# One reordering pass over a fused attention and feed-forward kernel: prologue, PSUM banks, stores and tail

## The chip, the cores and the metric

The kernel runs on the 8 NeuronCores of one Trainium2 chip. Each core works on its own two batch rows and nothing is exchanged between cores. The metric is the device time of the slowest core, in microseconds (us). The engines are named as the profile names them: PE (TensorE matmul; PEld is its weight load), DVE (VectorE), ACT (ScalarE), POOL (GpSimd) and SP (SyncE, which issues all DMAs of this kernel).

## The reference, cut to what matters

The input x is 16 x 1024 x 256 in f32, so a core has 2 x 1024 tokens of 256 features.

```
xn = layernorm(x)                                  # over the 256 features
ct_q, ct_kv = xn@Wd_q + b, xn@Wd_kv + b            # 256 -> 128
query = ct_q@Wu_q + b + rope(ct_q@Wq_r + b)        # 16 heads of 16
key   = ct_kv@Wu_k + b + rope(xn@Wk_r + b)
value = ct_kv@Wu_v + b
s = softmax(query key^T / sqrt(272)) value @ Wo + b
t(w)  = sign(w) * (|w| > 0.5*mean|w|)              # ternary weights
rms(a) = a / (sqrt(mean(a*a)) + 1e-8)
h = gelu(rms(xn) @ t(w_up)^T)                      # 256 -> 1024
g = silu(rms(h) @ t(w_down)^T)                     # 1024 -> 256
out = x + s * g
```

## The kernel before, in words

The program has two parts with a barrier between them; a third part, an exact path for values out of range, is only entered when a flag asks for it. Each engine's instruction list is written out by hand in the order in which it runs, and engines wait for each other through semaphores. So an instruction that waits holds up everything behind it on its engine.

**Part 1, `project`,** goes over four blocks of 512 tokens (`m` or `n` = 0 to 3, two for each batch row). A block is worked on in eight slots `f`, one for each 128 hidden features: PE multiplies `up(m, f)` (y, the normalised and rms-scaled x in two f16 halves, by the ternary up weights), ACT's `hidden` takes the gelu in PSUM (line 761), its square and an f16 copy (line 780), DVE's `lower_hidden` (line 897) takes the rest of the f16 split and by that frees the bank, and PE later runs `down` (line 574). Between these stand the query, key and value projections of block m and, from slot 4 on, the first steps of block m+1, so that the blocks overlap: `transpose_xn`, `compress` (ct_q and ct_kv), `q_angles`, `transpose_y`, `k_angles`. In the loop `first_slots(m)` is slots 0 to 3 and `second_slots(m)` slots 4 to 7; block 3 has `last_slots`, with sampled score maxima in the gaps.

The normalising factors come from DVE's `statistics` (bn_stats, bn_aggr) and POOL's `factors` (lines 1049 to 1063): an addition, a power of -1/2, and then a chain of small steps up to `ln_shift`, each of which signals `ln_step`. `normalise` on ACT (line 699) writes xn. In block 0 `scale_first_block` on DVE writes y, in the others `scale_for_hidden` on ACT.

PSUM has eight banks. `shared` serves the first dummy products and the weight sums, `HIDDEN` (two banks) the up products in turn, `PAIR` (three in turn) every projection and transpose, and `DOWN` (two) the down products. A planner, `order` with `pair_uses`, names for each use the bank and its previous user, and PE's `claim` waits until that user has been read.

The weights are rounded to ternary form on the chip: ACT sums |w| (`sum_sizes`), PE totals it (`total_sizes`), DVE forms limits (`limits_of`), a comparison (`negative_weights`, line 861) and the rounded f16 weights (`round_weights`, line 867). For w_up this stands before the loop, for w_down in the first slots of block 0.

PE begins with `WARM_START` = 18 dummy products of a tile of ones (line 659; an f32 product leaves two rows in the trace), before the transposes of the first xn.

SP's list has the loads, then for each block `stores(n)`: the full, high and low parts of q and k to DRAM. The next block but one writes the same SBUF tiles, so `with_angles(n, ...)` on DVE (line 918) waits for the `full` stores of block n-1. After `stores(1)` come `load_group` for all four head groups of batch row 0 (12 DMAs of 64 KB each, line 124), then `stores(2)` and `stores(3)`.

**Part 2, `attend`,** goes over 8 groups of 4 heads in 16 steps each: PE multiplies scores (line 1498), ACT takes the exponential of 1024 columns (line 1586, 256 times), PE multiplies by the values and a column of ones (line 1456), which gives the denominators. The output projection runs in pieces in between. After the last group `finish` on PE and `normalise_last` on DVE handle the last 512 tokens: the denominators are turned to columns by PE (line 1539), inverted, widened (line 1642), spread by PE (line 1547) and multiplied (line 1651), and PE makes the last four output tiles (line 1559). `gate_pair` on DVE (line 1667) multiplies a pair of output tiles by the gate, POOL adds pairs 0, 2 and 4 to the residual (line 1767), DVE adds pair 6 (line 1736), and SP stores each pair. `find_out_of_range` and PE's last total make the flag for the exact path.

The lines that set block 0's bank order and the position of the operand loads are:

```
PAIR = [2, 3, 4]
DOWN = [5, 6]
...
order.append((u, PAIR[turn % 3]))
...
for g in range(NG):
    sc.load_group(sp, 0, g)
stores(2)
stores(3)
```

## Time and profile before

| | |
|---|---|
| median of 3 runs (430.13, 430.76, 454.02) | 430.76 us |
| the profiled execution's own time | 433.15 us |
| its span on the slowest core (core 4); the other cores | 430.8 us; 423.8 to 428.3 us |
| busy share of the span: PE, ACT, DVE, POOL | 90%, 80%, 47%, 27% |
| projections, until the first score products | 0 to 168.0 us |
| attention, until the last exponential | 168.0 to 415.2 us |
| tail | to 430.8 us |
| mean granted TensorE clock, core 4; all cores | 0.959; 0.959 to 0.971 |

A run is one launch on all eight cores; the span is from a core's first to its last instruction, and the execution's own time lies 2.35 us above the span of its slowest core. In a timeline, a row is one instruction or several of one line merged: start, duration from the first start to the last end, engine, line, operation and tiles; the square bracket at its end says how long the engine was idle before it and what ended that. The granted clock is a share of TensorE's full speed.

### The profile page before, as it was taken

To read this page: it belongs to the slowest core of one execution; us is meant where nothing else is said; L and a number is where in the kernel's file an instruction comes from. 1 tells how busy PE (TensorE), PEld (TensorE's weight loads), DVE (VectorE), ACT (ScalarE), POOL (GpSimd) and SP (SyncE) were. 2 spreads that over 40 slices of the span, in tenths; PEclk is the share of its full clock that TensorE was granted. 3 is DMA by queue.
4 is the path that set the end of the run, shared out by engine and by line. 5 is a ranking of instruction groups with operands and counts; after the bars stand their busy time and mean duration, and the time that the engine had idled before them with its cause. 6 is when DMAs were issued, how large, how long until landed. Compare 5 with 4: busy or idle time off the path is not lost.

```text
span 430.8 us, 6549 instructions; the slowest of 8 cores (423.8 to 430.8 us)
## 1 busy us (share of the span) xinstructions
PE 388.1 (90%) x2454; PEld 149.0 (35%) x2454; DVE 201.7 (47%) x322; ACT 344.3 (80%) x433; POOL 118.3 (27%) x109
## 2 busy tenths in 40 slices
PE   6896799999979987999888889999999999999982
PEld 6443356656546562211111112222222222223332
DVE  2686885896575760122000271201661243664674
ACT  1557667867735665899999999999999999999950
POOL 7046873974932912000071000000000080000012
PEclk9598899999999995999999999999999999999998
DMA  7824303256822302000511402203204405003103
GB/s 198 263 96 131 115 2 117 80 121 127 191 53 91 107 5 36 15 2 2 115 36 23 102 0 50 75 0 53 73 2 88 134 2 146 2 0 51 26 0 106
DMA packets 24439, 30.53 MB, mean 71 GB/s; under 512 B 5104, under 2 KB 17200, under 8 KB 24400
## 3 DMA queue, kind: packets, MB, share of 16 engines
q1 hardware_dynamic: 24400, 30.04, 27.4%
q8 instruction: 21, 0.34, 0.3%
q14 instruction: 18, 0.15, 0.1%
HBM read 15.50 MB, written 10.55 MB: 60 GB/s over the span
## 4 chain that ended last, share of the span: by engine, by line
PE 34%; ACT 21%; issue 3%; DVE 2%; DVEq 0%
ACT probs L1586 21%; PE sums L1456 18%; PE scores L1498 8%; PE shared L1472 5%; PE sums L1504 1%; PE shared L168 1%; DVE raw L1609 1%; PE scores L1559 0%; DVE gated_bias L1642 0%; DVE x_r L1736 0%; PE scores L1547 0%; PE scores L1525 0%; PE shared L1539 0%; DVE probs L1667 0%; DVE rden_t L1640 0%
## 5 line engine op out<-in xcount | busy, mean ns | idle before, releaser
L1586 ACT ACTIVATE probs<-scores 128x1024 f32<-128x1024 f32 x256 | 240.8, 1066 | 6.9 <-PE scores L1498 4.6
L1456 PE MATMUL sums<-probs,v_ones 128*32 128x512 f32 x1024 | 136.4, 604 | 15.4 <-ACT probs L1586 13.1
L1498 PE MATMUL scores<-stack_q,stack_k 49*128 49x512 f16 x512 | 80.7, 384 | 2.8 <-PEq L229 2.8
L1756 POOL TENSOR_TENSOR gated_bias<-gate_s,bo_s 128x1024 f32<-128x1024 f32 x4 | 9.6, 2401 | 169.9 <-DMA x_r<-in_x 169.5
L761 ACT ACTIVATE bank<-bank 128x512 f32<-128x512 f32 x32 | 18.8, 588 | 37.2 <-PE bank L510 37.2
L1609 DVE COPY raw<-sums 128x512 f32<-128x512 f32 x16 | 11.1, 692 | 75.5 <-PE sums L1456 75.5
L1456 PEld LDWEIGHTS sums<-probs,v_ones 128*32 128x32 f32 x1024 | 20.5, 107 | 74.3 <-ACT probs L1586 73.2
L1498 PEld LDWEIGHTS scores<-stack_q,stack_k 49*128 49x128 f16 x512 | 16.2, 94 | 70.5 <-ACT probs L1586 55.0
L1680 DVE TENSOR_TENSOR gated<-shared,gate_s 128x256 f32<-128x256 f32 x28 | 11.8, 421 | 58.1 <-PE shared L1472 58.1
L510 PE MATMUL bank<-xT,pack 128*128 128x512 f32 x64 | 34.4, 674 | 4.2 <-DVE v_ones L943 2.2
L574 PE MATMUL bank<-wdn_t,h_parts 128*128 128x256 f16 x256 | 32.7, 273 | 1.6 <-DVE h_parts L897 1.6
L510 PE MATMUL bank<-yT,wup_t 128*128 128x512 f16 x128 | 33.5, 384 | 0.0
L1472 PEld LDWEIGHTS shared<-wo_s,o 128*128 128x128 f32 (+1 forms) x112 | 16.6, 187 | 47.0 <-issue 42.8
L574 PEld LDWEIGHTS bank<-wdn_t,h_parts 128*128 128x128 f16 x256 | 24.9, 98 | 14.9 <-issue 9.1
L1631 DVE RECIPROCAL den_s<-den_s 128x256 f32<-128x256 f32 (+1 forms) x16 | 28.0, 1752 | 0.6
L1472 PE MATMUL shared<-wo_s,o 128*128 128x128 f32 (+1 forms) x112 | 27.3, 326 | 0.0
L897 DVE TENSOR_TENSOR h_parts<-bank,h_parts 128x512 f16<-128x512 f32 x32 | 22.0, 687 | 8.5 <-ACT h_parts L780 7.7
L510 PE MATMUL bank<-ct,pack 128*128 128x512 f32 x48 | 24.5, 599 | 0.2 <-DVE rot_q L927 0.2
L1767 POOL TENSOR_TENSOR x_r<-x_r,probs 128x512 f32<-128x512 f32 x3 | 3.8, 1265 | 67.1 <-DVE probs L1667 67.1
L510 PEld LDWEIGHTS bank<-xT,pack 128*128 128x128 f32 x64 | 13.0, 215 | 17.3 <-issue 15.3
L780 ACT CAST h_parts<-bank 128x512 f16<-128x512 f32 x32 | 18.5, 579 | 0.0
L510 PEld LDWEIGHTS bank<-yT,wup_t 128*128 128x128 f16 x128 | 12.6, 100 | 16.8 <-issue 8.5
(133 smaller groups left out, 424.8 us busy)
## 6 DMA issues: line engine op xcount, KB each, us to landing
stack_q<-q_halves SPq DMA_DIRECT2D x48, 64.0 KB, 2.2
stack_k<-k_halves SPq DMA_DIRECT2D x48, 64.0 KB, 2.2
q_full<-rot_q SPq DMA_DIRECT2D x4, 512.0 KB, 4.0
k_full<-rot_k SPq DMA_DIRECT2D x4, 512.0 KB, 5.2
x_r<-in_x SPq DMA_DIRECT2D x4, 512.0 KB, 5.0
out<-x_r SPq DMA_DIRECT2D x8, 256.0 KB, 2.8
den_s<-raw SPq DMA_DIRECT2D x28, 64.0 KB, 2.3
o<-raw SPq DMA_DIRECT2D x28, 64.0 KB, 2.3
```

The source lines that it names most:

```text
L510: last = nc.tensor.matmul(out, w, m, start=(j == 0), stop=(j == len(pairs) - 1))
L574: last = nc.tensor.matmul(out, h_parts[:, i, f, t * P:(t + 1) * P], c["wdn"][:, f], start=(f == 0 and i == 0 and t % 2 == 0), stop=(f == K ...
L761: nc.scalar.activation(h, h, ACT.Gelu).then_inc(gelu_done, 1)
L780: nc.scalar.copy(h_parts[:, 0, f], h).then_inc(hhi_ready, 1)
L897: nc.vector.tensor_tensor(h_parts[:, 1, f], region("up", m, f), h_parts[:, 0, f], ALU.subtract).then_inc(rd["up"], 1)
L1456: last = nc.tensor.matmul(sums[32 * j:32 * j + 32], v_ones[:, b, s % KT, g * GH + j], probs[:, s % 2, j], start=(s % KT == 0), stop=(s % K ...
L1472: mm = nc.tensor.matmul(projected[:, columns], o[rows, k, t * P:(t + 1) * P], wo_s[rows, k, columns], start=True, stop=True)
L1498: mm = nc.tensor.matmul(scores[:, slot(G, s, i), r], sc.stack["k"][rows, g, col, s % KT * P:(s % KT + 1) * P], sc.stack["q"][rows, g, col, ...
L1586: nc.scalar.activation(probs[:, n % 2, 2 * i:2 * i + 2], scores[:, (2 * n + i) % RING], ACT.Exp, scale=SCORE_SCALE).then_inc(exp_done, 1)
L1609: nc.vector.tensor_copy(raw[:, G % 2, half * BT:(half + 1) * BT], sums[:]).then_inc(evacuated, 1)
L1631: nc.vector.reciprocal(den[rows, k, at], den[rows, k, at]).then_inc(rden_ready, 1)
L1680: nc.vector.tensor_tensor(to, projected, gate[:, b, t // NT, t % NT], ALU.mult).then_inc(y_free, 1)
```

## The change

Five things are edited; the arithmetic stays the same but for the form of a few factors.

1. **Prologue.** `WARM_START` goes from 18 to 36. The factors of the first block move from POOL to DVE (`first_factors`) except for the power, and those of xn come ahead of those of y; a step is added (`LN_STEPS` 9). xn of the first block is made half by DVE (tiles 0 and 1), half by ACT (tiles 2 and 3). `upper_part(0)` goes ahead of `sum_sizes(0)` on ACT. `up(0, 0)` goes ahead of `k_angles(0, 1)` on PE, and `statistics(1)` in between `with_angles(0, 1)` and `with_angles(0, 2)` on DVE.
2. **Block 0.** On POOL `factors_of_xn(1)` goes ahead of `rotate(0, 1)`, and `factors_of_y(1)` behind it. On ACT `normalise(1)` goes behind `hidden(0, 2)` and `upper_heads(0, 1)`. On PE `values(0, ...)` come ahead of `transpose_xn(1)`, which moves to slot 3; on DVE `read_values`, `round_weights(1)` and `largest(0, 0)` come ahead of `read_xT(1, ...)`.
3. **Banks.** `PAIR` has four banks in turn, and `DOWN` is `shared` and bank 6. The eight dummy products at the end of part 1 write bank 1.
4. **Stores.** `stores(2)` stands between the operand loads of groups 0 and 1 and those of groups 2 and 3.
5. **Tail.** The flag's reductions and PE's last total move behind the last four output tiles, `gate_pair(0)` moves into `normalise_last` behind the widening of 1/den, and pairs 2 and 4 come before the flag's last step.

```
-    WARM_START = 18
+    WARM_START = 36
...
-    LN_STEPS = 8
+    LN_STEPS = 9
...
-    PAIR = [2, 3, 4]
-    DOWN = [5, 6]
+    PAIR = [2, 3, 4, 5]
+    DOWN = [shared, bank[6]]
...
+        if m == 0 and f in (2, 3):
+            return [("v", m, 0), ("v", m, 1)] if f == 2 else [("xT", n, 0), ("xT", n, 1)]
...
-        for g in range(NG):
+        for g in range(NG // 2):
             sc.load_group(sp, 0, g)
         stores(2)
+        for g in range(NG // 2, NG):
+            sc.load_group(sp, 0, g)
         stores(3)
...
             up(m, 2)
-            if m + 1 < N:
+            if m == 0:
+                values(0, 0)
+                values(0, 1)
+            elif m + 1 < N:
                 transpose_xn(m + 1)
...
             up(m, 3)
+            if m == 0:
+                transpose_xn(1)
+                return
...
+            pe.wait_ge(rd["up"], KF * N)
             for i in range(WARM_PRODUCTS):
-                nc.tensor.matmul(shared[:], c["wup"][:, 0, 0:P], c["wup"][:, 1, 0:BT], start=True, stop=True)
+                nc.tensor.matmul(bank[1][:], c["wup"][:, 0, 0:P], c["wup"][:, 1, 0:BT], start=True, stop=True)
...
         k_angles(0, 0)
+        up(0, 0)
         k_angles(0, 1)
...
+        def normalise_half_of_first_block():
+
+            act.wait_ge(ln_step, 4)
+            for t in range(NT // 2, NT):
+                nc.scalar.activation(xn[:, t], x_s[:, 0, t], ACT.Identity, scale=ln["scale"][:, 1, t:t + 1],
+                                     bias=ln["shift"][:, 1, t:t + 1]).then_inc(xn_ready, NT // 2)
...
             hidden(m, 1)
             upper_heads(m, 0)
+            hidden(m, 2)
+            upper_heads(m, 1)
             if m == 0:
                 normalise(1)
-            hidden(m, 2)
-            upper_heads(m, 1)
...
-        normalise(0)
+        normalise_half_of_first_block()
+        upper_part(0)
         sum_sizes(0, "wup")
-        upper_part(0)
...
+        def first_factors():
+
+            dve.wait_ge(mv_done, NT)
+            mean = mv[:, :, 0]
+            dve.wait_ge(halfs_filled, 6)
+            nc.vector.tensor_tensor(ln["var"][:], mv[:, :, 1].unsqueeze(1).broadcast_to([P, 2, NT]), c["ln_eps"][:],
+                                    ALU.add).then_inc(ln_step, 1)
+            nc.vector.tensor_tensor(ln["less"][:], mean, c["minus"][:], ALU.mult).then_inc(ln_step, 1)
+            dve.wait_ge(ln_step, 3)
+            nc.vector.tensor_tensor(ln["shift"][:, 1], ln["less"][:], ln["scale"][:, 1], ALU.mult).then_inc(ln_step, 1)
+            dve.wait_ge(ln_step, 4)
+            for t in range(NT // 2):
+                nc.vector.tensor_scalar(xn[:, t], x_s[:, 0, t], ln["scale"][:, 1, t:t + 1], ln["shift"][:, 1, t:t + 1],
+                                        ALU.mult, ALU.add).then_inc(first_xn_ready, 1)
...
+            if m == 0:
+                read_values(0, 0)
+                lower_hidden(0, 2)
+                read_values(0, 1)
+                round_weights(1, "wdn")
+                largest(0, 0)
+
+                read_xT(1, 0)
+                read_xT(1, 1)
+                lower_hidden(0, 3)
+                return
...
+            if m == 0:
+                factors_of_xn(1)
             rotate(m, 1)
             if m == 0:
-                factors(1)
+                factors_of_y(1)
...
-            if not exact:
-
-                pe.wait_ge(over_ready, 2)
-                nc.tensor.matmul(for_max[:, 0:2], ones[:], over[:], start=True, stop=True).then_inc(over_total, 1)
...
+            if not exact:
+
+                pe.wait_ge(over_ready, 2)
+                nc.tensor.matmul(for_max[:, 0:2], ones[:], over[:], start=True, stop=True).then_inc(over_total, 1)
...
-            nc.vector.tensor_reduce(den_max[:, B * KD * NCH:], turned, AX.X, ALU.max).then_inc(den_max_ready, 1)
-            if not exact:
-                find_out_of_range()
+            gate_pair(0)
             for chunk in range(HALF_CHUNKS):
...
+            nc.vector.tensor_reduce(den_max[:, B * KD * NCH:], turned, AX.X, ALU.max).then_inc(den_max_ready, 1)
+            if not exact:
+                find_out_of_range()
...
-            gate_pair(0)
             normalise_last()
+            gate_pair(2)
+            gate_pair(4)
             if not exact:
                 dve.wait_ge(over_total, 1)
...
-            for t in range(2, TILES, 2):
-
-                gate_pair(t)
             t = TILES - 2
+            gate_pair(t)
```

## Rows read from the trace of the kernel before

**Rows 1.** Stages on core 4: stretch, length, busy (instructions) by engine, clock, DMA share, GB/s.
```profile
72.03:103.23 31.20, 31.20 (x173) 19.43 (x172) 24.71 (x37) 23.46 (x42) 22.68 (x22) 1.00 0.47 119
103.23:137.41 34.18, 31.71 (x174) 19.29 (x172) 22.11 (x29) 19.63 (x34) 18.94 (x14) 1.00 0.46 111
168.00:415.30 247.30, 231.84 (x1664) 53.78 (x1664) 82.46 (x132) 240.75 (x256) 19.06 (x8) 0.99 0.20 45
```

**Rows 2.** Timeline of the prologue: start, duration, engine, line, operation, tiles, idle before.
```profile
1.06 6.97 PE L659 MATMUL shared<-ones_s 128*128 128x128 f32 x36 [1.06 <-DVE ones_s L1012]
...
6.37 1.65 POOL L1052 TENSOR_TENSOR ln_scale<-ln_var,halfs 128x8 f32<-128x8 f32 x1
...
10.44 2.08 ACT L699 ACTIVATE xn<-x_s,ln_shift,ln_scale 128x256 f32<-128x256 f32 x4 [8.20 <-POOL ln_shift L1063]
...
11.19 2.08 PE L494 MATMUL bank<-pack,xn 128*128 128x128 f32 x8 [3.16 <-ACT xn L699]
...
14.53 3.75 PE L510 MATMUL bank<-xT,pack 128*128 128x512 f32 x4 [1.26 <-DVE xT L886]
```

**Rows 3.** Stretches at the lower clock, core 4, same columns as in rows 1.
```profile
14.50:20.20 5.70, 5.67 (x8) 2.61 (x9) 2.82 (x5) 1.54 (x2) 0.00 (x0) 0.50 0.83 233
...
47.80:51.00 3.20, 3.20 (x4) 1.24 (x5) 3.20 (x6) 0.66 (x2) 3.20 (x2) 0.50 0.61 173
160.70:173.90 13.20, 10.40 (x26) 3.53 (x25) 1.31 (x5) 7.31 (x11) 2.23 (x3) 0.50 0.23 42
```

**Rows 4.** Timeline of block 0 on core 4.
```profile
27.12 1.27 POOL L1085 TENSOR_TENSOR rot_q<-rot_q 128x512 f32<-128x512 f32 x1 [16.71 <-DVE rot_q L918]
...
30.80 1.29 POOL L1086 TENSOR_TENSOR rot_k<-rot_k 128x512 f32<-128x512 f32 x1
...
34.21 0.74 DVE L927 SCALAR_TENSOR_TENSOR rot_k<-bank,pack,rot_k 128x512 f32<-128x512 f32 x1
...
34.79 1.65 POOL L1059 TENSOR_TENSOR ln_r<-ln_rmse,minus_one 128x4 f32<-128x4 f32 x1
...
35.12 1.29 DVE L861 TENSOR_SCALAR gate_s<-gate_s,minus_limit 128x2048 f32<-128x2048 f32 x1
...
41.94 3.87 DVE L867 SCALAR_TENSOR_TENSOR wdn_t<-gate_s,limit 128x2048 f16<-128x2048 f32 x1
...
43.62 4.17 POOL L1108 TENSOR_TENSOR low_k<-rot_k,high_k 128x1024 f16<-128x1024 f32 x1
43.70 1.88 PE L510 MATMUL bank<-xT,pack 128*128 128x512 f32 x4
...
45.73 1.21 DVE L934 TENSOR_REDUCE qk_max<-rot_q 128x1 f32<-128x1024 f32 x1
...
46.86 0.74 DVE L943 TENSOR_TENSOR v_ones<-bank,buv_s 128x256 f32<-128x256 f32 x2
...
47.75 3.62 PE L510 MATMUL bank<-xT,pack 128*128 128x512 f32 x4 [2.16 <-DVE v_ones L943]
...
51.20 1.04 PE L574 MATMUL bank<-wdn_t,h_parts 128*128 128x256 f16 x8
```

**Rows 5.** Timeline around the stores of block 2.
```profile
110.98 0.55 SPq L431 DMA_DIRECT2D q_full<-rot_q  x1
...
120.57 1.28 DVE L918 SCALAR_TENSOR_TENSOR rot_q<-bank,pack,angles 128x1024 f32<-128x1024 f32 x1 [7.24 <-DMA k_full<-rot_k]
```

**Rows 6.** Waits by pair, us, times, longest: core 1 at 95:135.
```profile
PE bank L510 <- DVE rot_q L918: 1.8, 1, 1.8
```

**Rows 7.** Waits in block 3, core 4, 137:168.
```profile
PEld bank L168 <- DVE maxima L175: 1.5, 3, 0.6
```

**Rows 8.** Timeline of the tail.
```profile
418.56 1.37 DVE L1642 COPY gated_bias<-rden_t 128x512 f32<-128x512 f32 x1
...
422.45 2.49 POOL L1767 TENSOR_TENSOR x_r<-x_r,probs 128x512 f32<-128x512 f32 x2 [2.80 <-DVE probs L1667]
...
424.17 1.31 DVE L1736 TENSOR_TENSOR x_r<-x_r,probs 128x512 f32<-128x512 f32 x1
```

More of the change, by code:

```diff
@@ L396, in project @@
             for u in pair_uses(m, f):
-                order.append((u, PAIR[turn % 3]))
+                order.append((u, PAIR[turn % len(PAIR)]))
                 turn += 1
-    order.append((("ss", N - 1, 0), PAIR[turn % 3]))
+    order.append((("ss", N - 1, 0), PAIR[turn % len(PAIR)]))
     bank_of, user_before = {}, {}
@@ L571, in down @@
             for t in range(NT):
-                out = bank[DOWN[t // 2]][:, t % 2 * D:(t % 2 + 1) * D]
+                out = DOWN[t // 2][:, t % 2 * D:(t % 2 + 1) * D]
                 for i in range(2):
@@ L1027, in _ @@
         dve.wait_ge(loaded["angles_loaded0"], 16 * len(sources["angles_loaded0"]))
-        for i in range(4):
+        for i in range(2):
+            with_angles(0, i)
+        statistics(1)
+        for i in range(2, 4):
             with_angles(0, i)
@@ L1136, in slots @@
             if n + 1 < N:
-                factors(n + 1)
+                factors_of_xn(n + 1)
+                factors_of_y(n + 1)
             diagonal_keys(m)
```

68 lines of the change are left out of this document (41 added, 27 removed).

## The prediction

> **What bounds the kernel now.** I read the stretches by stage first, then the timeline of each stage that the change touches, then waits and clock in it. Attention comes first because it is the largest: in its 247.3 us ACT is busy for 240.75 and PE for 231.84 [rows 1]. The change edits nothing there, so that stage moves as a whole and all that can be won lies before 168 us and after 415 us. Among the projections one block takes 31.20 us, and PE is busy in all of it: the steady pace is PE's work itself, and a fourth PAIR bank has no wait to remove there. The next block, with the same work, takes 34.18 us with PE busy for 31.71 [rows 1]. That difference, block 0 and the prologue are what there is to win.
>
> In the prologue the reader should see that PE's dummies end at 8.03 us, that the transposes then wait for ACT's xn (11.19), that xn waits for a chain on POOL whose power ended at 8.02 and whose last step at 10.44, and that from 14.50 to 20.20 PE works at a granted clock of 0.50, 1.2 of its 2.4 GHz: four products take 3.75 us [rows 2, 3] where the same kind takes 1.88 at full clock [rows 4]. In block 0, `compress(1, 0)` at 43.70 and `compress(1, 1)` at 47.75 are 2.16 us apart because the second waits for a bank that `read_values` has yet to free, and the second runs at half clock [rows 3, 4].
>
> **Prologue, step by step.** POOL's power keeps its place (the addition ahead of it moves to DVE, one small step for another), so it still ends at about 8.0. Behind it stood five small steps, 2.4 us to 10.44; one DVE step of some 0.2 to 0.3 is left, by the estimate that five took 2.4 with the second power among them. Four tiles on ACT took 2.08 [rows 2]; two take 1.04, with DVE on the other two. xn is complete at 8.3 + 1.1 = 9.4 instead of 12.5. But PE is not free: 18 dummies leave 36 rows and took 6.97 us [rows 2]; at full clock a row of 512 columns takes 1.88/4 = 0.47 at most, so one of 128 columns 0.11 to 0.12, and 36 more take about 3.9 us (7.0 if all ran as the first did). So PE comes free at 8.03 + 3.9 = 11.9, and the transposes start no earlier than now. They should take half of 2.08, as neither ACT nor the clock holds them: 12.95 instead of 13.27, and the first compress 0.3 earlier. The gain is the clock: if it stays up, the first four products cost 1.88 instead of 3.75 and part of the next four as well. I take 2.7 us, the two savings (0.3, 1.87) and half a microsecond of the second product; the bounds are 0.3 (half clock as now) and 3.6. `with_angles(0, ...)` and POOL's first rotation then move from 27.12 to 24.4. Edits with one answer: the sum of |w_up| now runs behind y's cast on ACT and is still ready before PE's first compress is done; `statistics(1)` takes its place earlier in DVE's list and delays the last two rotations by as much as it freed behind them; `up(0, 0)` only changes places with a product that nobody waits for. They cost and bring nothing by themselves.
>
> **Block 0.** Here POOL takes the gain back. `factors_of_xn(1)` (two small steps, a power of 1.65 [rows 2], a small step: 2.5 us) now stands between the rotations, so the last rotation still ends at 24.4 + 2.5 + 2.5 + 2.5 = 31.9, against 32.09 now [rows 4]. `with_rest(0, 7)` on DVE waits for it and comes at 32.1 instead of 34.21, 2.1 earlier. Behind it DVE has limits and comparison (34.21 to 36.41 now: 2.2), values, `lower_hidden(0, 2)`, values (0.7 each, from 0.74: 2.0), the rounding, `largest` (1.2) and two copies of xT (0.7 each, as the other reads of a whole bank: 1.4). The rounding took 3.87, and it ended 2.2 us after 43.62, where POOL's `lower_heads` for q ended; POOL's next one then took 4.17 [rows 4]. So the two wait for each other in whole instructions, 2.2 is the rounding's own price, and it will meet the same two POOL instructions; I take 1.7 of waiting (none to 3.9). The sum is 32.1 + 2.2 + 2.0 + 1.7 + 2.2 + 1.2 + 1.4 = 42.8, and `compress(1, 0)` starts at 42.9, only 0.8 earlier than now. What is late next is therefore xT, no longer xn. But `compress(1, 1)` follows at once. ACT's xn of block 1, though moved behind `hidden(0, 2)`, is done at about 36.5, so PE's last product before it, `up(0, 4)`, ends by 38 and PE has stood idle for about 5 us, longer than the 2.16 before 47.75; the clock should again be at half for some 3.2 us [rows 3]: four products at 0.85 and four at 0.43, plus 0.2 of latency, end at 48.2, where the first `down` now starts at 51.20 [rows 4]. That is 3.0 us. If the clock stays up and the rounding waits for nobody, 6.1; if it waits for both POOL instructions and the half clock lasts 5.7 us as in the prologue, -0.4. From there on the block is PE's work, so this is the whole gain of edits 1 and 2: prologue and block 0 are one chain and are not added up.
>
> **Stores.** `q_full` of block 2 is issued at 110.98, behind 48 operand loads, and DVE waits 7.24 us, to 120.57, for `k_full` to land [rows 5]. PE loses 34.18 - 31.20 = 3.0 us by it on core 4 [rows 1] and 1.8 on core 1, the second slowest [rows 6]. With 24 of the 48 loads behind `stores(2)` the six stores wait for their data alone, land well before 116, and the stall goes. The 24 loads and the SP waits on `low` that they now stand behind end before `stores(3)` asks for SP (block 3's first `with_rest` is 30 us behind block 2's), and attention reads group 2 only after 32 steps. As core 4's loss is that of one execution, I take 2.4, between cores 4 and 1; bounds 0 and 3.0.
>
> **Banks.** With four in turn the sampled products of block 3 wait less for `maxima`: 1.5 us on the weight loads in three places, most of it under a running product [rows 7]. I take 0.4; bounds 0 and 1.5. The moved dummies at the end wait for a read that is long done: nothing.
>
> **Tail.** The widening took 1.37 us [rows 8] beside POOL's first addition; alone it should take 0.3 to 0.7, as `gate_pair(0)` now follows it. The last output tiles come up to 0.9 earlier. But the end is set by POOL: its additions of pairs 2 and 4 start when `gate_pair(2)` is done (422.45), take 2.49, and DVE's last addition ends at 425.48, 0.54 behind them [rows 8]. `gate_pair(2)` now stands behind the widening (0.7 to 1.0 earlier), `gate_pair(0)` (0.7 later), the two multiplications and the flag's steps, so it ends at about 422.2 as now. I take 0; bounds -0.4 and +1.0.
>
> **Sum.** 3.0 + 2.4 + 0.4 + 0 = 5.8 us. On the profiled execution, with core 4's own 3.0, that is 433.15 - 6.4 = 426.75; this execution stands 2.4 above the median, so from the median: 430.76 - 5.8 = 425.0.
>
> **A rule against it.** `factors_of_y(1)` now follows the rotation, so its power on POOL runs at about 32.6 to 33.6, when DVE's comparison wants to start (33.0). In the rows the two met as well: the power began at 34.79, the comparison at 35.12, and the comparison took its 1.29 and ended first, at 36.41, the power at 36.44 after 1.65 [rows 4]; so POOL waited and DVE lost nothing, and the sum above holds. The Trainium skill, "SBUF — State Buffer", section "Who interferes with whom", says that of a VectorE instruction in a 2-port mode and a GpSimd instruction the one that issues first keeps the shared ports for all of its length. By that rule DVE would wait some 0.6 us here, block 0 would give 2.4, and the time would be 425.6, still inside the forecast's own range.
>
> **Rivals.** (a) Forecast, 425.0 (422.2 to 426.8): 0.54. (b) Block 0 gives next to nothing, since the clock falls in the 2.3 us between dummies and compress (11.9 to 14.2, with only transposes in it; now it has fallen by 14.50 after dummies that end at 8.03 [rows 2, 3]), or since the rounding waits for both POOL instructions: 2.8 us in all, 428.0. For it speaks that xT depends on a DVE list made 4.6 us longer; against it the bank wait that surely goes: 0.24. (c) The clock stays up through `compress(1, ...)` and the rounding meets no one: 6.1 + 2.4 + 0.4 = 8.9, 421.9; the 5 us of idle PE speak against it: 0.17. (d) Slower: behind the idle stretch in block 0 the clock stays at half, as it does for 13.2 us around the start of attention [rows 3]. Each microsecond at half costs PE 0.5; the forecast has 3.2 in it, so the gain of 5.8 is gone at 3.2 + 11.6 = 14.8 us, and at 20 us the time is 433.4. PE is busy without a break from there, while around 168 us it had gaps (10.40 of 13.20), so 0.05. That the moved stores and the banks do nothing, on a slowest core that loses nothing at `k_full`, gives 427.8 and has its chance with (b).
>
> **Range and chances.** 421.0 to 428.9 leaves out (d) and the far end of (c). A change of 2%, 8.6 us, is about the least that a measurement of this kernel can tell from none. Faster by over 2% (below 422.1) has the larger part of (c) and a little of (a): 0.18; slower by over 2% (above 439.4) needs (d) for 30 us: 0.03; within 2%: 0.79.
>
> **What would show it.** Right: transposes not before 10.5 on any core, clock 1.00 from 14 to 20; compress(1, 0) at about 43 with compress(1, 1) at its heels at 0.50; no wait of DVE on `k_full`; a block length of 31.2 twice; the tail from the last exponential within 0.4 of now. Wrong: compress before 41 or after 45, a stall on `shared`, or first score products that move by other than the sum.

## The result, and the profile after

The changed kernel takes **426.97 us** (median of 6 runs, 426.65 to 428.18), the kernel before 430.25 us in the runs beside it (lowest 429.74): a ratio of 0.9927 with a 95% interval of 0.9909 to 0.9944, that is 3.3 us less (every ratio, and every time in the table of runs below, leaves out runs in which one die as a whole ran slower). Forecast were 425.0 us and 5.8 us less, with a range of 421.0 to 428.9: the range holds the time, the size of the gain was overrated by 2.5 us. The profiled execution took 428.0 us on its slowest core (core 0, span 426.2; the others 422.0 to 425.0), against 433.15 and 430.8 before.

Where it went is seen when each core's trace is cut at the same instructions. The sum of squares is the 16 narrow products (`sum_of_squares`, line 601 after and 586 before) with which PE closes a block. These are means over the eight cores of one execution of each kernel, in us:

| stretch | before | after | difference |
|---|---|---|---|
| start to the first product with w_down | 50.57 | 47.66 | -2.9 |
| from there to the first sum of squares | 18.18 | 18.18 | 0 |
| first sum of squares to the second (block 1) | 31.20 | 31.20 | 0 |
| second to third (block 2) | 32.51 | 31.20 | -1.3 |
| third to fourth (block 3) | 24.55 | 23.94 | -0.6 |
| fourth to the first exponential | 8.79 | 9.38 | +0.6 |
| attention, first to last exponential | 246.12 | 246.13 | 0 |
| last exponential to the span's end | 15.14 | 16.04 | +0.9 |

The sum is -3.3. That the medians differ by 3.3 too is in part chance: the execution traced before took 2.9 us more than its median, the one after 1.0 us more, and time less the slowest core's span, which the table does not hold, fell from 2.35 to 1.8 us.

Stages after, on core 0: the stretch, its length, busy time with instructions of PE, weight loads, DVE, ACT and POOL, then the granted clock, DMA share and GB/s. These are blocks 1 and 2 and attention, as in [rows 1], and the three stretches at the lower clock, as in [rows 3]:

```profile
67.33:98.53 31.20, 31.20 (x175) 19.42 (x173) 24.68 (x38) 23.45 (x43) 22.72 (x23) 1.00 0.39 119
98.53:129.73 31.20, 31.20 (x174) 19.43 (x173) 22.20 (x30) 19.71 (x35) 18.90 (x14) 1.00 0.40 119
163.52:409.58 246.06, 230.66 (x1658) 53.60 (x1656) 81.46 (x129) 240.77 (x256) 19.10 (x8) 0.99 0.19 45
14.20:17.60 3.40, 3.40 (x6) 1.43 (x6) 1.01 (x4) 1.44 (x3) 0.00 (x0) 0.50 0.89 252
41.50:48.30 6.80, 5.34 (x7) 2.25 (x8) 5.13 (x14) 1.89 (x4) 6.30 (x6) 0.50 0.39 116
154.10:167.80 13.70, 10.92 (x32) 4.99 (x32) 1.32 (x5) 7.70 (x12) 2.23 (x3) 0.50 0.16 41
```

Block 2 is now as long as block 1, and PE is busy in all of it: the 34.18 of [rows 1] is gone. In block 0 the clock still falls, and stays at 0.50 for 6.8 us in one piece. Before, on core 4, it fell twice there for 3.4 us each (37.4 to 40.9 and 47.7 to 51.1), of which [rows 3] show the second: the time at the lower clock is the same.

The timeline of the prologue and of block 0 on core 0 (start, duration, engine, line, operation, tiles, number, and in brackets the idle time before with what ended it), against [rows 2, 4]:

```profile
3.78 6.95 PE L682 MATMUL shared<-ones_s 128*128 128x128 f32 x60
9.13 1.09 ACT L728 ACTIVATE xn<-x_s,ln_shift,ln_scale 128x256 f32<-128x256 f32 x2 [6.89 <-DVE ln_shift L909]
10.57 1.04 PE L509 MATMUL bank<-pack,xn 128*128 128x128 f32 x8
13.51 3.08 PE L525 MATMUL bank<-xT,pack 128*128 128x512 f32 x4 [1.90 <-DVE xT L939]
...
32.69 1.02 POOL L1126 TENSOR_TENSOR ln_r<-ln_rmse,minus_one 128x4 f32<-128x4 f32 x1
33.63 1.29 DVE L891 TENSOR_SCALAR gate_s<-gate_s,minus_limit 128x2048 f32<-128x2048 f32 x1
33.79 1.18 POOL L1128 TENSOR_TENSOR ln_scale<-ln_scale,ln_r 128x4 f32<-128x4 f32 x1
35.19 1.82 PE L509 MATMUL bank<-pack,xn 128*128 128x128 f32 x8 [0.79 <-ACT xn L721]
36.31 2.12 POOL L1173 TENSOR_TENSOR low_q<-rot_q,q_rows 128x1024 f16<-128x1024 f32 x1
36.75 3.82 DVE L897 SCALAR_TENSOR_TENSOR wdn_t<-gate_s,limit 128x2048 f16<-128x2048 f32 x1
38.39 4.17 POOL L1173 TENSOR_TENSOR low_k<-rot_k,high_k 128x1024 f16<-128x1024 f32 x1
40.50 1.21 DVE L987 TENSOR_REDUCE qk_max<-rot_q 128x1 f32<-128x1024 f32 x1
41.63 1.27 DVE L939 COPY xT<-bank 128x512 f32<-128x512 f32 x2
42.96 6.35 PE L525 MATMUL bank<-xT,pack 128*128 128x512 f32 x8 [5.09 <-DVE xT L939]
49.14 0.60 PE L589 MATMUL shared<-wdn_t,h_parts 128*128 128x256 f16 x4
```

xT of block 1 stands in its bank from 37.0 (35.19 + 1.82). The copies that PE waits for come at 41.63, behind the rounding (3.82) and the maximum (1.21), and PE is idle for 5.09 us. That is the row to keep in mind. The same idle time is 5.05 to 5.09 us on six cores, 2.7 on core 3 and 3.8 on core 7.

### The profile page after: what moved, and what is told of

Its sections match the earlier page's. It is cut to its first block, busy times and chain, and to the rows that moved or that the text cites. A ratio compares the mean times of both kernels' runs of the same rounds, so it can differ in the third digit from the quotient of the medians.

```text
span 426.2 us, 6629 instructions; the slowest of 8 cores (422.0 to 426.2 us)
## 1 busy us (share of the span) xinstructions
PE 387.4 (91%) x2490; PEld 151.6 (36%) x2490; DVE 200.3 (47%) x332; ACT 343.7 (81%) x431; POOL 117.1 (27%) x105
## 4 chain that ended last, share of the span: by engine, by line
PE 34%; ACT 22%; issue 3%; DVE 1%; POOL 1%; POOLq 0%
ACT probs L1655 22%; PE sums L1525 18%; PE scores L1567 8%; PE shared L1541 5%; PE shared L168 1%; PE sums L1573 1%; DVE raw L1678 1%; POOL x_r L1836 1%; PE scores L1594 0%; PE sums L1594 0%; DVE gated_bias L1718 0%; PE shared L1608 0%; DVE probs L1737 0%; POOLq L1230 0%; PE scores L1616 0%
## 5 line engine op out<-in xcount | busy, mean ns | idle before, releaser
L1525 PE MATMUL sums<-probs,v_ones 128*32 128x512 f32 x1024 | 136.4, 604 | 15.5 <-ACT probs L1655 13.1
L1541 PEld LDWEIGHTS shared<-wo_s,o 128*128 128x128 f32 (+1 forms) x112 | 16.6, 187 | 47.0 <-issue 43.6
L589 PE MATMUL shared<-wdn_t,h_parts 128*128 128x256 f16 x128 | 19.2, 273 | 1.7 <-DVE h_parts L950 1.6
L589 PE MATMUL bank<-wdn_t,h_parts 128*128 128x256 f16 x128 | 19.2, 273 | 0.0
```

The lines of the kernel that those rows point to most:

```text
L589: last = nc.tensor.matmul(out, h_parts[:, i, f, t * P:(t + 1) * P], c["wdn"][:, f], start=(f == 0 and i == 0 and t % 2 == 0), stop=(f == K ...
L1525: last = nc.tensor.matmul(sums[32 * j:32 * j + 32], v_ones[:, b, s % KT, g * GH + j], probs[:, s % 2, j], start=(s % KT == 0), stop=(s % K ...
L1541: mm = nc.tensor.matmul(projected[:, columns], o[rows, k, t * P:(t + 1) * P], wo_s[rows, k, columns], start=True, stop=True)
```

## The experiments

Times are medians; ratios, with their 95% intervals, are to the kernel before on the same chip. The runs were made on several chips. A gain over the kernel before is worked out from the ratio and 430.25; a difference between two edited kernels is that of their medians, and is checked against the traces.

| run | time | ratio to the kernel before |
|---|---|---|
| changed kernel, first runs | 426.97 | 0.9927 (0.9909 to 0.9944) |
| changed kernel, again | 427.04 | 0.9936 (0.9909 to 0.9964) |
| stores alone | 430.06 | 0.9946 (0.9919 to 0.9974) |
| prologue and block 0 alone | 429.18 | 0.9950 (0.9930 to 0.9970) |
| old tail | 426.84 | 0.9890 (0.9851 to 0.9929) |
| 18 dummies | 428.44 | 0.9920 (0.9892 to 0.9948) |
| three banks | 426.69 | 0.9938 (0.9914 to 0.9962) |
| gap filled | 426.23 | 0.9927 (0.9904 to 0.9951) |
| store order | 426.97 | 0.9942 (0.9919 to 0.9965) |
| xT first | 421.08 | 0.9751 (0.9717 to 0.9786) |
| xT first, gap filled | 420.29 | 0.9744 (0.9729 to 0.9760) |
| xT, then rounding, gap filled | 419.05 | 0.9719 (0.9703 to 0.9735) |

The reference for the edits of the second group:

> The changed kernel itself, unedited, beside the three edits of this group, so that each has its reference on the same chip. Every theory expects 427.0 us (426.6 to 428.2), a ratio of 0.993 to the kernel before, and the clock falling at the last sum of squares on some cores (9.6 to 9.9 us from there to the first exponential) and later on the others (8.7 us).

It came at 427.04, with seven cores at 9.6 to 9.9 us between the last sum of squares and the first exponential and one at 8.7; in the first trace they were five and three.

### Stores alone

The kernel before, with one edit:

```diff
-        for g in range(NG):
+        for g in range(NG // 2):
             sc.load_group(sp, 0, g)
         stores(2)
+        for g in range(NG // 2, NG):
+            sc.load_group(sp, 0, g)
```

> The kernel before with one edit alone: the stores of block 2 between groups 1 and 2 of the operand loads. Theory S (the prediction's term): block 2, between the sums of squares of blocks 1 and 2, takes 31.20 us on all eight cores instead of 31.20 to 34.18; DVE has no wait for k_full. Taken off core by core from the spans of the kernel before, the slowest is then 427.8 against 430.8 in that execution; time 430.25 - 2.4 = 427.85 (427.2 to 428.5). Rival 1 (the moved operand loads come late for attention, or the stores of block 3 then wait): block 2 takes 31.20 but the sum of squares of block 3 or the first score products come as late as before: 430.2. Rival 2 (the slowest core loses nothing at k_full): 429.5 to 430.3 although the block is shorter on others.

Block 2 takes 31.20 us on all eight cores. On core 6, the slowest, q_full is issued 1.6 us ahead of the second sum of squares (101.93) and k_full 3.6 us behind it; in [rows 5] q_full came 10.4 us behind that instruction (110.98 against 100.58 on core 4; the 103.23 of [rows 1] is a later product), since the operand loads were ahead of it:

```profile
100.31 0.55 SPq L431 DMA_DIRECT2D q_full<-rot_q  x1
105.55 0.51 SPq L431 DMA_DIRECT2D k_full<-rot_k  x1
```

The ratio of 0.9946 is 2.3 us (1.1 to 3.5) of 430.25: theory S, rival 1 falls, and so does rival 2, as the three slowest cores before lost 2.0 to 3.0 us there. The median of 430.06 is outside what was expected (427.2 to 428.5), but the kernel before was slower on this chip too (431.9), so the ratio is what can be read. In the mean of the cores block 2 is only 1.3 us shorter than before; the interval allows that as well as 2.4.

### Prologue and block 0 alone

The changed kernel without the other three edits:

```diff
-    PAIR = [2, 3, 4, 5]
-    DOWN = [shared, bank[6]]
+    PAIR = [2, 3, 4]
+    DOWN = [bank[5], bank[6]]
...
-        for g in range(NG // 2):
+        for g in range(NG):
             sc.load_group(sp, 0, g)
         stores(2)
-        for g in range(NG // 2, NG):
-            sc.load_group(sp, 0, g)
...
+            gate_pair(0)
             normalise_last()
```

> The changed kernel with stores, banks and tail as before the change: what is left is the prologue and block 0 (the reordered factors, half of xn on DVE, 36 dummies, DVE's and POOL's lists of block 0; the bank order of v and xT in block 0 is that of the change). Theory A (the prediction's term of 3.0 us stands by itself): the first product with w_down comes 2.5 to 3.2 us earlier than in the kernel before, in the mean of the cores, the wait for k_full stays as it was (block 2 takes 31.2 to 34.2 us), the last sum of squares at 8.5 to 8.8 us; time 430.25 - 3.0 = 427.3, a ratio of 0.991 to 0.995. Rival 1 (the wait for k_full takes back what block 0 gains, since the operand loads ahead of the stores end when they end): block 2 grows to 34 to 37 us and the time is 429.5 to 430.3. Rival 2 (block 0 and the tail of the stores sum to more than the whole change gave): time 426.5 or less, so that one of the other edits costs more than a microsecond.

The first product with w_down comes at 47.63 in the mean of the cores, 2.9 us earlier than before: theory A in the trace. But the time gained only 2.2 us (1.3 to 3.0) where 3.0 was expected, and block 2 takes 33.2 to 34.4 us, 33.55 in the mean instead of 32.51. On core 0, the waits of DVE in that stretch (engine, what it waits for, from whom: us in total, times, longest):

```profile
DVE rot_q L969 <- DMA k_full<-rot_k: 6.9, 1, 6.9
```

So rival 1 is a third right: 1.0 of the 2.9 us went into a longer wait at k_full. The terms of block 0 and of the stores are not independent: with the stores moved, block 0's gain comes through whole, and moving the stores is then worth 2.35 us in the mean of the cores (33.55 to 31.20) instead of 1.3.

### 18 dummies

```diff
-    WARM_START = 36
+    WARM_START = 18
```

> The changed kernel with 18 dummy products at the start instead of 36. Theory D (the longer run of dummies is what kept the clock up through the first real products): the clock falls at 10 to 12 us as in the kernel before, on every core, for 6.8 us or more; the transposes start up to 1 us earlier, but the first four compress products take 3.75 instead of 1.88 us and the first gelu comes 1.0 to 1.9 us later (at 24 to 26.5 instead of 22.9 to 24.8); block 0 passes on about half of that, time 427.0 + 0.8 = 427.8 (427.2 to 428.6). Rival 1 (the gain before the first gelu is all from the reordered factors): the first gelu comes no later, time 426.5 to 427.1. Rival 2 (block 0 is paced by POOL and DVE whatever the prologue does): the first gelu comes later, the first product with w_down does not, time 426.8 to 427.2.

Seven of the eight cores fall to 0.50 at 10.1 to 12.4 us, core 1 does not. On core 7 the first compress products, and the stretch:

```profile
14.03 3.75 PE L525 MATMUL bank<-xT,pack 128*128 128x512 f32 x4 [2.77 <-DVE xT L939]
12.40:19.20 6.80, 5.17 (x8) 2.60 (x9) 3.75 (x8) 3.64 (x4) 0.00 (x0) 0.50 0.65 135
```

The same four products on core 7 of the changed kernel:

```profile
13.26 1.96 PE L525 MATMUL bank<-xT,pack 128*128 128x512 f32 x4 [1.50 <-DVE xT L939]
```

The first gelu comes at 25.3 in the mean against 23.6, the first product with w_down at 49.5 against 47.7, and the time is 428.44, 1.5 us longer than the changed kernel's (the ratios, 0.9920 and 0.9927, do not tell the two apart; the traces do). Theory D: the dummies are worth 1.8 of the 2.9 us of prologue and block 0. Block 0 passes the delay on whole, not by half as theory D had it, and both rivals fall.

### xT first

The changed kernel, DVE's list of block 0:

```diff
                 read_values(0, 1)
+                read_xT(1, 0)
+                read_xT(1, 1)
+                lower_hidden(0, 3)
                 round_weights(1, "wdn")
                 largest(0, 0)
-
-                read_xT(1, 0)
-                read_xT(1, 1)
-                lower_hidden(0, 3)
                 return
```

> The changed kernel with DVE's list of block 0 in another order: the two copies of xT of block 1 and the lower part of hidden tile 3 ahead of the rounding of w_down and the maximum of q. Theory X (xT behind the rounding is what holds PE in block 0, and the half clock follows from that idle time): the transposes of xn end at 37.0 on core 0, the copies at 38.3, compress of block 1 starts at about 38.5 instead of 42.96 with less than 1.5 us of idle time ahead of it and at the full clock (8 products in 3.8 instead of 6.35 us); the first product with w_down then waits for the rounding alone and comes at 42.5 to 44.5 instead of 49.14. Time 426.97 - 4.7 = 422.3 (421.5 to 423.5). Rival 1 (the rounding then meets both of POOL's lower_heads and ends at 45 or later): first product with w_down at 46 to 47, time 424.5. Rival 2 (block 0 is held by the other engines, not by PE, once PE starts earlier): first product with w_down early, but the stretch from it to the first sum of squares grows from 18.18 to 20 us or more, time 425 to 426.5. Rival 3 (the clock falls all the same): compress early but at half clock, time 424.5 to 425.

421.08 us, 5.9 less than the changed kernel, and a little better than expected (421.5 to 423.5). In the means of the traces 5.1 us of it lie ahead of the first product with w_down (47.66 to 42.55) and 0.6 between the last sum of squares and the first exponential (9.38 to 8.77), where the clock now falls later. The timeline on core 4:

```profile
36.26 1.29 DVE L939 COPY xT<-bank 128x512 f32<-128x512 f32 x2
37.60 3.70 PE L525 MATMUL bank<-xT,pack 128*128 128x512 f32 x8 [0.41 <-DVE xT L939]
37.72 2.13 POOL L1172 TENSOR_TENSOR low_k<-rot_k,high_k 128x1024 f16<-128x1024 f32 x1
38.07 2.32 DVE L958 TENSOR_TENSOR sq_sum<-sq_sum,sq 128x512 f32<-128x512 f32 x1
40.31 2.34 DVE L897 SCALAR_TENSOR_TENSOR wdn_t<-gate_s,limit 128x2048 f16<-128x2048 f32 x1
42.76 0.60 PE L589 MATMUL shared<-wdn_t,h_parts 128*128 128x256 f16 x4 [1.45 <-issue]
```

The idle time ahead of compress is 0.41 us instead of 5.09, the eight products take 3.70 instead of the 6.35 of core 0 above, and six of the eight cores have no half clock in block 0 at all. The stretch from the first product with w_down to the first sum of squares stays at 18.18 us. Theory X; rivals 1 and 2 fall, and rival 3 holds at most for the two cores on which the clock still fell for 3.4 us. The rounding, no longer crossed by low_q (POOL's `lower_heads` for q), takes 2.34. But it waits for L958, DVE's addition to the sum of squares, which was issued 0.35 us behind POOL's low_k and took 2.32 us instead of the 0.68 of its undisturbed rows, so it ended only after low_k. PE then waits 1.45 us for the rounding: the next thing to move.

### xT first, the gap filled; then the rounding next

The first of these adds the filled gap (below) to xT first:

> The changed kernel with two edits: DVE's list of block 0 with the copies of xT and the lower part of hidden tile 3 ahead of the rounding (as in the run with xT first), and the six dummies ahead of the last down of block 3. Theory: the two gains are of different stretches and add only where the clock falls at the last sum of squares. With xT first that was so on two cores only (8.9 to 9.0 us to the first exponential, 8.7 on the others), so the time is that of xT first, 421.1, less 0.2 at most: 420.9 (420.4 to 421.3). Rival (each saves what it saved alone, 5.9 and 0.8): 420.3.

420.29 us: the rival's number, each edit saving nearly what it saved alone. But the traces side with the theory. All eight cores are at 8.5 to 8.7 us from the last sum of squares to the first exponential, which is 0.1 us less in the mean than with xT first alone (8.66 against 8.77); the rest of the 0.8 us between the two medians is not the filled gap's, and as the two runs were on different chips its cause is open. The second puts the rounding straight behind xT:

```diff
                 read_xT(1, 1)
-                lower_hidden(0, 3)
                 round_weights(1, "wdn")
+                lower_hidden(0, 3)
                 largest(0, 0)
```

> As the last, but on DVE the rounding of w_down comes straight behind the two copies of xT, and the lower part of hidden tile 3 behind the rounding. With xT first, DVE's sum of squares (L958, issued 38.07) took 2.32 instead of 0.68 us, until POOL's low_k, issued 0.35 earlier, ended, and the rounding behind it ended at 42.65, 1.35 us after PE's last compress product. Theory P (of DVE and POOL the one that issues first runs, and the other waits for its whole instruction): the rounding issues at 37.6, ahead of low_k at 37.7, and takes 2.1 to 2.4 us; low_k takes 4.1 to 4.2; the first product with w_down follows the last compress product with no gap, at 41.0 to 41.6 instead of 42.1 to 43.3; time 420.9 - 1.2 = 419.7 (419.2 to 420.3). Rival 1 (the rounding waits for low_k all the same): rounding 3.8 to 4.2 us, ends at 41.8, first product with w_down at 41.9, time 420.1 to 420.6. Rival 2 (what was put behind the rounding, the lower part of hidden tile 3, now holds the next hidden tile, and PE waits there instead): first product with w_down at 41.4, but 18.18 us to the first sum of squares grow to 19.5, time 420.9.

419.05 us, faster than both kernels: 7.9 to 8.0 less than the changed one, and 0.9719 of the one before. On core 4:

```profile
37.27 2.45 DVE L900 SCALAR_TENSOR_TENSOR wdn_t<-gate_s,limit 128x2048 f16<-128x2048 f32 x1
37.41 3.70 PE L525 MATMUL bank<-xT,pack 128*128 128x512 f32 x8 [0.41 <-DVE xT L942]
37.52 4.18 POOL L1175 TENSOR_TENSOR low_k<-rot_k,high_k 128x1024 f16<-128x1024 f32 x1
40.95 0.60 PE L589 MATMUL shared<-wdn_t,h_parts 128*128 128x256 f16 x4
```

Theory P in each row: now the rounding is issued 0.25 us ahead of low_k and takes 2.45, and it is low_k that takes 4.18 instead of 2.13. The first product with w_down follows compress without a gap, at 40.95 (expected 41.0 to 41.6). That holds on seven cores; on core 3 it comes at 43.05 and the clock falls, and that core is the slowest.

### Three banks, and the filled gap

```diff
-    PAIR = [2, 3, 4, 5]
-    DOWN = [shared, bank[6]]
+    PAIR = [2, 3, 4]
+    DOWN = [bank[5], bank[6]]
```

> The changed kernel with three PAIR banks (2, 3, 4) and the gates' sums in banks 5 and 6, as before the change; all else as changed. Theory B (the fourth bank saves 0.6 us in the last stretch of block 3 and does nothing elsewhere): the stretch from the third to the fourth sum of squares takes 24.55 instead of 23.94 us on all cores, blocks 1 and 2 still take 31.20 each, and block 0 moves by less than 0.3 us; time 427.0 + 0.6 = 427.6. Rival 1 (the fourth bank also carries block 0, where compress(1, 1) no longer waits for a bank): the first product with w_down comes 1 us or more later; time 428 to 429.5. Rival 2 (the denser last stretch brings the clock's fall forward, to the last sum of squares, and the four banks cost there what they save): with three banks 8.5 to 8.7 us from the last sum of squares to the first exponential on more cores than in the changed kernel, time 426.5 to 427.2.

The last stretch of block 3 takes 24.53 to 24.55 us on all cores (0.6 more), the first product with w_down is no later (47.5 in the mean, against 48.1 for the changed kernel beside it and 47.7 in the first trace, so rival 1 falls), and the time is 426.69, the same within the spread of the runs. The 0.6 us come back at once, as rival 2 had it: on all eight cores the first exponential comes 8.7 us behind the last sum of squares. Core 0 of the changed kernel, and then core 0 with three banks:

```profile
152.79 0.61 PE L589 MATMUL shared<-wdn_t,h_parts 128*128 128x256 f16 x4 [1.63 <-DVE h_parts L950]
153.67 2.98 PE L601 MATMUL bank<-ones_s,gate_s 128*128 128x1 f32 x16
```

```profile
151.72 1.05 PE L589 MATMUL bank<-wdn_t,h_parts 128*128 128x256 f16 x8 [1.63 <-DVE h_parts L950]
152.61 1.84 PE L601 MATMUL bank<-ones_s,gate_s 128*128 128x1 f32 x16
```

The same 16 products take 1.84 us at the full clock and 2.98 where it falls to half 0.4 us after their start. But the reason that rival 2 gave, the denser stretch, does not stand: the run with stores alone also has three banks, and there the clock falls at the sum of squares on seven of eight cores (9.4 to 9.8 us). Ahead of it both have the same 1.63 us in which PE waits for DVE. That this wait is the condition was tested by filling it:

```diff
+            pe.wait_ge(rd["up"], KF * N - 1)
+            for i in range(6):
+                nc.tensor.matmul(bank[0][:], c["wup"][:, 0, 0:P], c["wup"][:, 1, 0:BT], start=True, stop=True)
             down(m, KF - 1)
             sum_of_squares(m)
```

> The changed kernel with six more dummy products (128x512, operands of w_up, into the bank of hidden tile 6, which has been read) ahead of the last down of block 3, where PE waits 1.63 us for DVE's lower part. Theory G (the idle 1.63 us ahead of the last down is what lets the clock fall at the sum of squares): the sum of squares takes 1.84 us instead of 2.98 on all cores, and the first exponential comes 8.7 us after it began, instead of 9.6 to 9.9 on the cores where the clock falls there; the slowest core gains up to 1.1 us, time 427.0 - 0.8 = 426.2. Rival 1 (the clock falls there whatever PE does, at a moment that is set from elsewhere): sum of squares still at half clock on most cores, time 427.0. Rival 2 (the dummies run into the last down): the last down starts later than DVE's lower part allows, time 427.2 to 428.

On core 0 of that run:

```profile
150.11 0.61 PE L589 MATMUL shared<-wdn_t,h_parts 128*128 128x256 f16 x4 [0.34 <-DVE h_parts L953]
150.99 1.84 PE L601 MATMUL bank<-ones_s,gate_s 128*128 128x1 f32 x16
```

All eight cores have 8.7 us here, where the unedited kernel had one of eight and three of eight. The sixteen of the two later runs with the gap filled have it too (8.5 to 8.7), but with xT first alone six of eight already did. The time is 426.23 against 427.04; against the kernel before the two intervals overlap, so the 0.8 us rests on the medians and the traces. In the means of the traces (the unedited run beside it) 0.9 us is won up to the first exponential (9.64 to 8.71), and attention gives 0.4 of it back (246.10 to 246.54), so the edit itself is worth about 0.5. Theory G holds in so far as the filled wait keeps the clock up in this kernel. The wait alone does not decide: with three banks it is there, and the clock stayed up on all eight cores. On which cores the clock falls when the wait is there stays open: both numbers of banks have shown both.

### The tail: old order, and another order of the stores

```diff
-            gate_pair(0)
+            nc.vector.tensor_reduce(den_max[:, B * KD * NCH:], turned, AX.X, ALU.max).then_inc(den_max_ready, 1)
+            if not exact:
+                find_out_of_range()
...
+            gate_pair(0)
             normalise_last()
```

> The changed kernel with DVE's and PE's order in the tail put back as it was (flag steps ahead of the multiplications, gate_pair(0) ahead of the widening); everything else as changed. Theory T (the new order of the tail loses): after the last exponential the span runs on for 15.0 to 15.6 us as in the kernel before, instead of 15.6 to 16.6; POOL's addition of pair 4 ends about 9.7 us after the last exponential instead of 10.15, and the last two stores are issued in about 0.4 us each instead of 0.7 to 1.45. Time 426.97 - 0.7 = 426.3 (425.9 to 426.7). Rival (the longer end is the stores' own landing, which differs from run to run, and not the order): the end stays 15.6 to 16.6 us and the time 427.0. Second rival (the new order wins, and the stores hide it): slower than the changed kernel, 427.5 or more.

First the tail after the change on core 0 (the last exponential ends at 409.58), to be read against [rows 8]:

```profile
412.92 0.43 DVE L1711 COPY gated_bias<-rden_t 128x512 f32<-128x512 f32 x1
416.73 3.00 POOL L1836 TENSOR_TENSOR x_r<-x_r,probs 128x512 f32<-128x512 f32 x2 [1.34 <-DVE probs L1737]
417.92 0.69 DVE L1805 TENSOR_TENSOR x_r<-x_r,probs 128x512 f32<-128x512 f32 x1
```

The widening is down from 1.37 to 0.43, and DVE's last addition ends 9.03 us behind the last exponential instead of 10.25. POOL's additions of pairs 2 and 4 take 3.00 instead of 2.49 and end at 10.15 instead of 9.71, and the stores go in order, so pair 6 waits for pair 4. With the old order (core 0, last exponential at 408.23):

```profile
411.56 1.37 DVE L1711 COPY gated_bias<-rden_t 128x512 f32<-128x512 f32 x1
415.45 2.49 POOL L1836 TENSOR_TENSOR x_r<-x_r,probs 128x512 f32<-128x512 f32 x2 [2.80 <-DVE probs L1736]
417.17 1.31 DVE L1805 TENSOR_TENSOR x_r<-x_r,probs 128x512 f32<-128x512 f32 x1
```

The issues are back where they were, yet the spans end 15.0 to 16.6 us behind the last exponential (15.7 in the mean) and the time is 426.84: nearer the rival's 427.0 than theory T's 426.3, though the wide interval of the ratio would allow either. So the order is not shown to be what makes the end longer: with the old one back it is still 0.6 us longer than in the kernel before (15.1), and the unedited kernel's second trace has 15.8. The other edit lets pair 6 go first:

```diff
-            for t in range(0, TILES, 2):
+            for t in (0, 2, 6, 4) if b == B - 1 else (0, 2, 4, 6):
```

> The changed kernel with the last four output stores issued in the order 0, 2, 6, 4 in place of 0, 2, 4, 6: DVE's last addition (pair 6) now ends ahead of POOL's last one (pair 4), and the store of pair 6 then need not wait for it. Theory O (what is left of the tail is that the two last stores are issued behind POOL's last addition, one after the other): pair 6 is issued at about 9.1 us after the last exponential, pair 4 at 10.2, each in 0.4 us instead of 0.4 and 0.7 to 1.45; the span ends 0.4 to 0.9 us earlier after the last exponential (15.0 to 15.8 us), time 426.4. Rival (the end is the landing of the stores, which takes 3.5 to 5.5 us from the last issue and is not sooner for an earlier issue of half of them): the end stays at 15.6 to 16.6 us, time 427.0.

Pair 6 is issued at 9.1 us and pair 4 at 10.2 on seven of the eight cores, as theory O has it; the last issue still takes 0.4 to 1.5 us, the spans end after 14.7 to 16.8 us, and the time is 426.97. The rival: when the stores are issued within this microsecond does not set the end. What sets it, between the last issue and SP's last wait 4 to 6 us later, was not found.

## Why the prediction was right or wrong, step by step

**Block 0 and prologue: 3.0 us forecast, 2.9 in the mean of the cores** (2.5 on core 4, the one that the sum was made on). The chain came as written: on core 4 the dummies ended at 12.28 (11.9 forecast), POOL's first rotation stood at 24.22 (24.4), `with_rest(0, 7)` at 32.03 (32.1) and compress at 42.29 (42.9); the rounding took 3.82 on core 0 with 1.68 of waiting in it (1.7 taken: low_q ended at 38.43, the rounding had been issued at 36.75). One share was misjudged: the prediction gave nearly all of the prologue's gain to the clock, but in the mean of the cores the first rotation came 3.5 us earlier, and with 18 dummies only 1.7 of that are lost (23.6 to 25.4), so about half came from the other edits of the prologue. That the next thing late would be xT is what the 5.09 us of idle time show. The half clock lasted 6.8 us on six cores instead of the 3.2 taken from [rows 3], which show one of two such stretches of block 0, so compress took 6.35 us on core 0 and 6.60 on core 4 where the sum had 5.3. But it started earlier than forecast on seven cores, and in the mean of the cores the two misses nearly cancel, by luck. The prediction's own sum held the better kernel: it had PE out of other work by 38, and counted rounding and maximum ahead of the copies of xT. Moving the copies is worth 5.9 us, as much as the whole forecast.

**The rule weighed.** The power of the second chain hardly met the comparison: it ended 0.08 us after that had been issued (33.71 against 33.63 on core 0), and the comparison took its 1.29; it was POOL's next small step, issued 0.16 us behind the comparison, that took 1.18 and ended with it. The term of 0.6 us was rightly left out, but because the two hardly met and not for the reason given, so this kernel did not put the rule to the test on that pair. The rule itself decides elsewhere in this block, with larger instructions: low_q ahead of the rounding (3.82), low_k ahead of DVE's sum (2.32 for 0.68), the rounding ahead of low_k (2.45, and 4.18 for 2.13). The Trainium skill, "SBUF — State Buffer", section "Who interferes with whom", says that a VectorE instruction with two inputs in SBUF contends with a GpSimd instruction that reads there, that issue order decides, and that the other blocks for the whole instruction; these rows agree. The pair of rows in [rows 4], where the power was issued 0.33 us first, took 1.65 instead of the 1.02 of here, and DVE lost nothing, does not follow it (nor do its counterparts on the other seven cores, 1.65 to 1.67 and 1.29); there the measurement decides, and this power is not to be priced by the rule.

**Stores: 2.4 us forecast, 2.3 (1.1 to 3.5) by the edit alone.** The wait is gone on every core. In the mean of the cores block 2 is 1.3 us shorter, from none to 3.0.

**Where the sum failed.** In the means over the cores the terms came out as 2.9 of 3.0 us for block 0 and prologue, 1.3 of 2.4 for the stores, nothing of 0.4 for the banks, and a loss of 0.9 in the tail where nothing was forecast: 3.3 instead of 5.8. The largest miss is the stores: the 2.4 was read off the two slowest cores of one execution and added, at full size, to a gain of block 0 that other cores share. Which core is slowest changes: core 4 before, core 0 after, and cores 0, 3, 5, 6 and 7 in the six runs of the changed kernel. Core 0 shows how little of a slowest core's price carries over: it gained 2.0 us at block 2 and 0.6 in block 3, but lost 0.7 in the prologue and block 0 (the only core on which the clock fell in the prologue, at 14.2), 1.1 ahead of the first exponential and 1.5 in the tail, so its span went from 425.5 to 426.2. The mean of the cores gained 3.3, the slowest core of the profiled execution 4.6. The step that failed first is therefore a term of the slowest core, put into a sum for the median of runs in which the slowest core changes.

**Two terms taken as nothing were losses.** From the last sum of squares to the first exponential the prediction saw no change and named the clock there only for attention's start [rows 3]; it cost 0.6 us in the mean, as the clock fell there on five cores instead of two. That is as much as the fourth bank saved in block 3 (0.6 us on all cores, 0.4 forecast), so the **banks** brought nothing: from the third sum of squares to the last exponential the means are 279.46 us before, 279.45 after and 279.49 with three banks. In the tail, taken at 0 with bounds of -0.4 and +1.0, the spans grew by 0.9 us in that trace; the mechanism, POOL's end, was right as far as it went (pair 4 at 10.15), but neither undoing the order nor letting pair 6 past it gave time back. Part of this loss may be no loss of time, as the time outside the spans fell by 0.6; that is not shown.

**Rivals.** The time lies 0.2 us beyond the forecast's own range (422.2 to 426.8), on the way to (b). (b), block 0 gives next to nothing since the clock falls between dummies and compress, is what happened on core 0 of the traced execution and on no other core of it. (c), the clock stays up and the rounding meets nobody, did not happen; the kernel with xT first, the rounding next and the gap filled comes nearest to it, with another order on DVE and with low_k as the one that waits: 419.05, where (c) had 421.9. By the prediction's own terms its 6.1 us for block 0 should read 6.4 (compress from 41.2 to 44.8, against 51.20), which makes it 421.6. (d) did not happen: the half clock in block 0 ended after 6.8 us.

## What to carry to other kernels

When a list for one engine is written out by hand, look in the trace for the moment at which each input of the bottleneck engine is ready and let nothing stand ahead of its copy that is wanted later: two copies moved ahead of two other instructions were worth more than all the edits of this change. Of two instructions on DVE and POOL that both read large tiles, put the one that somebody waits for first by a few tenths of a microsecond, and let the other pay. Add terms per core, not slowest core by slowest core, and price the work behind an idle stretch of PE at either clock.

## What the runs showed of the hardware that was not expected

- A wait of PE of 1.63 us ahead of the last products of a stage was followed by a fall of the clock to 0.50 within a microsecond on some cores, and 6 to 7 us later on others, with the same program; filled with six products no fall came within a microsecond on any of 24 cores, of which 16 had xT first as well; unfilled, with three banks, it did so on none of 8 cores in one run and on seven of 8 in another.
- Time less the slowest span was 2.1 to 2.6 us in every run of the kernel before and of the stores alone, and 1.7 to 1.9 for every kernel with the new prologue and block 0, whatever its banks, dummies or tail: 0.6 us of the gain lies outside the spans. Which instruction brings it is open. In these kernels the mean span also ends 15.5 to 16.3 us behind the last exponential, against 15.1 and 15.4 in the other two.
- Two output stores of 256 KB each, spread over 1.1 us of issue time instead of 0.5, ended no earlier.
